# Filling node blocks to single steps, with a three-bank running sum copied out at every step

**Profile.** The page is one execution under the profiler, slowest core; times in us unless marked ns, Lnnn a source line. Parts: engine busy times, 40 slices in busy tenths (PEclk is TensorE's granted clock), DMA queues, the critical chain, the costliest instruction groups (busy, mean ns, idle before and its releaser), DMA issues. The chain is left out here.

```text
span 6315.1 us, 82743 instructions
## 1 busy us (share of the span) xinstructions
PE 4885.5 (77%) x20462; PEld 2871.8 (45%) x20462; DVE 4285.6 (68%) x15028; ACT 2167.6 (34%) x5836; POOL 4037.2 (64%) x4498
## 2 busy tenths in 40 slices
PE   7888888678778877877787745777777777777778
PEld 4533333333333333333333323665656566565656
DVE  6699999677777777777777744555555555555555
ACT  2278887233333333333333311222222222222223
POOL 2389997566666666666666646666666666666662
PEclk9999999898999999899999977888888888888889
DMA  3200000677777777777777744444444444444441
GB/s 73 64 5 1 1 1 1 176 209 205 208 208 206 207 205 209 205 207 206 207 205 206 206 129 117 118 121 115 119 116 121 117 120 118 116 121 116 119 118 50
DMA packets 331644, 848.19 MB, mean 134 GB/s; under 512 B 75165, under 2 KB 105167, under 8 KB 331187
## 3 DMA queue, kind: packets, MB, share of 16 engines
q0 software_dynamic: 219136, 683.92, 39.0%
q1 hardware_dynamic: 109763, 158.20, 8.7%
q10 hardware_dynamic: 2288, 0.79, 0.1%
HBM read 816.28 MB, written 26.36 MB: 133 GB/s over the span
## 5 line engine op out<-in xcount | busy, mean ns | idle before, releaser
L1371 POOL DMA_INDIRECT out_rows<-table,shared_node_of x1712 | 1631.4, 953 | 938.2 <-issue 440.7
L1126 POOL DMA_INDIRECT heads_rows<-table,shared_node_of x1712 | 1621.8, 947 | 950.3 <-issue 512.0
L1300 PE MATMUL heads_banks<-heads_rows,heads_hot 128*128 128x512 f32 x3424 | 1840.4, 669 | 4.3 <-DVE heads_rows L1182 2.6
L1516 PE MATMUL out_banks<-out_rows,out_hot 128*128 128x256 f32 x3424 | 1161.6, 432 | 120.7 <-issue 57.9
L1182 DVE TENSOR_TENSOR heads_rows<-heads_rows,heads_ps_k 128x512 f32<-128x512 f32 x1712 | 1158.2, 677 | 8.6 <-remote 3.8
L1248 ACT ACTIVATE sums<-heads_banks x856 | 505.5, 598 | 1611.9 <-PE heads_banks L1300 790.7
L1516 PEld LDWEIGHTS out_banks<-out_rows,out_hot 128*128 128x128 f32 x3424 | 736.1, 219 | 293.9 <-issue 104.5
L1300 PEld LDWEIGHTS heads_banks<-heads_rows,heads_hot 128*128 128x128 f32 x3424 | 630.3, 205 | 522.5 <-issue 475.7
L1421 DVE TENSOR_TENSOR late_sums<-out_banks,late_sums 128x256 f32 x856 | 356.9, 417 | 599.6 <-remote 451.2
L2053 PE MATMUL moe_ps_y<-late_w,moe_hidden 128*125 128x256 f32 x1600 | 567.4, 443 | 247.2 <-issue 103.9
L579 POOL TENSOR_SCALAR sort_plain_lane<-sort_lanes_h,sort_place 125x128 f16<-125x128 f16 x990 | 692.4, 712 | 61.8 <-ACT sort_by_lane L884 27.5
(11 more groups left out here) (347 smaller groups left out, 6025.1 us busy)
## 6 DMA issues: line engine op xcount, KB each, us to landing
heads_lanes<-lane_rows SPq DMA_DIRECT2D x214, 256.0 KB
out_lanes<-lane_rows SPq DMA_DIRECT2D x214, 256.0 KB
heads_rows<-table,shared_node_of POOLq DMA_INDIRECT x1712
out_rows<-table,shared_node_of POOLq DMA_INDIRECT x1712
table<-proj_rows SPq DMA_DIRECT2D x50, 227.5 KB
table<-mid_rows SPq DMA_DIRECT2D x50, 113.8 KB
sort_member<-in_x SPq DMA_DIRECT2D x5, 1120.0 KB
moe_x_raw<-in_x SPq DMA_DIRECT2D x50, 112.0 KB
```

Source lines behind the costliest of these rows:

```text
L1126: nc.gpsimd.indirect_dma_start(out=rows[:, g % RING, j, :], out_offset=None, in_=table[:, :], in_offset=bass.IndirectOffsetOnAxis(ap=node_ ...
L1300: ins = nc.tensor.matmul(banks[:, bass.ds(info[r], width)], hot[:, g % HOTS, j, :], rows[:, g % RING, j, 0:width], start=False, stop=True, ...
L1371: nc.gpsimd.indirect_dma_start(out=rows[:, g % RING, j, :], out_offset=None, in_=table[:, :], in_offset=bass.IndirectOffsetOnAxis(ap=node_ ...
L1516: ins = nc.tensor.matmul(banks[:, g % BANKS, j // RUN, :], hot[:, g % HOTS, j, :], rows[:, g % RING, j, 0:FEAT], start=j % RUN == 0, stop= ...
```

**Timings so far.**

- median of 3 runs: 6316.76 us
- the profiled execution: time, span: 6317.11 us, 6315.1 us
- TensorE busy (matmul): 4885.5 us, 77%
- VectorE busy: 4285.6 us, 68%
- GpSimd busy: 4037.2 us, 64%
- ScalarE busy: 2167.6 us, 34%
- TensorE weight load busy: 2871.8 us, 45%

**Task.**

```python
h = x @ W.T + b                                   # 8 heads of 64, then one layer of 256
score = (h @ a[:d])[src] + (h @ a[d:])[dst]
e = jnp.exp(-jax.nn.leaky_relu(score, ALPHA))
h_prime = jax.ops.segment_sum(e[:, None] * h[dst], src, num_segments=N)
h_prime = layernorm(h_prime) * g + beta           # then elu
...
# experts, on the normed result
for e in range(E):
    h = jax.nn.gelu(tokens @ w1[e] + b1[e], approximate=False)
    out = out + combine[:, e:e + 1] * (h @ w2[e] + b2[e])
```

**Change tried.** Blocks are filled to a multiple of one step instead of two. The bound falls to 1664 steps in 416 groups. Both stages now sum a block in one of three banks until the block is done. ScalarE copies the bank out after every step (to the block's place if the step is its last, else to one of two places that nobody reads), and TensorE clears a bank with the zero matmul before every step. In the out stage VectorE's addition is gone. Values loaded to registers, for four groups: heads stage on TensorE from 24 to 48 (16 block numbers, 32 bank numbers) and on ScalarE from 16 to 32; out stage on TensorE from 8 to 48, on ScalarE from 0 to 32, on VectorE from 8 to 0. The score banks of the heads stage go from two to one and the scores are made three groups ahead, not four. `LATE_OUT` goes from 16 to 4 steps, and the out stage's ring of gathered rows from 9 to 8 groups. Three small tiles move to make room.

```diff
-RUN = 2
-PER = GROUP // RUN
-MOST_RUNS = (EDGES + RUN * P * BLOCKS) // (RUN * P)
-MOST_TILES = MOST_RUNS * RUN
+MOST_TILES = (EDGES + P * BLOCKS) // P
...
-HEADS_RING, OUT_RING = 6, 9
+HEADS_RING, OUT_RING = 6, 8
...
-ADDED_LATE = 2
-LATE_OUT = LATE + (ADDED_LATE + 1) * GROUP
+LATE_OUT = LATE
...
@@ aggregate_heads, ScalarE
                 for j in range(GROUP):
-                    step, run, r = g * GROUP + j, g * PER + j // RUN, j // RUN
-                    if j % RUN == RUN - 1:
-                        bank, place = info[r], info[PER + r]
-                        act.wait_ge(s["summed"], run + 1)
-                        nc.scalar.activation(sums_of[:, bass.ds(place * width, width)], banks[:, bass.ds(bank, width)], ACT.Copy)\
-                            .then_inc(s["taken"], 1)
+                    step, bank, place = g * GROUP + j, info[j], info[GROUP + j]
+                    act.wait_ge(s["summed"], step + 1)
+                    nc.scalar.activation(sums_of[:, bass.ds(place * width, width)], banks[:, bass.ds(bank, width)], ACT.Copy)\
+                        .then_inc(s["taken"], 1)
                     if j == 1 and g + AHEAD < GROUPS:
                         make_weight(g + AHEAD)
@@ aggregate_heads, TensorE
+            def source_scores(g):
+                if g % IDS == 0:
+                    first, count = g * GROUP, min(IDS, GROUPS - g) * GROUP
+                    _, found = nc.values_load_multi_w_load_instructions(
+                        step_info[0:1, first:first + count], engines=(mybir.EngineType.PE,), min_val=0, max_val=BLOCKS - 1,
+                        skip_runtime_bounds_check_because="the sort writes them within bounds")
+                    blocks["now"] = [nc.s_assert_within(v, 0, BLOCKS - 1, skip_runtime_bounds_check_because="a block") for v in found]
                 pe.wait_ge(s["turn_made"], g + 1)
-                if g >= SCORE_BANKS:
-                    pe.wait_ge(s["reduced"], g - SCORE_BANKS + 1)
+                if g:
+                    pe.wait_ge(s["reduced"], g)
...
+            def bank_info(g):
+                _, found = nc.values_load_multi_w_load_instructions(
+                    step_info[64:65, g * 2 * GROUP:(g + 1) * 2 * GROUP], engines=(mybir.EngineType.PE,), min_val=0,
                     max_val=(SUM_BANKS - 1) * 512, skip_runtime_bounds_check_because="the sort writes them within bounds")
                 return found
...
             for g in range(GROUPS):
-                ahead = g + SCORE_AHEAD < GROUPS
-                info = values((g + SCORE_AHEAD) * 3 * PER, (3 if ahead else 2) * PER)
+                info = bank_info(g)
                 pe.wait_ge(s["hot_made"], g + 1)
                 for j in range(GROUP):
-                    step, run, r = g * GROUP + j, g * PER + j // RUN, j // RUN
-                    if j % RUN == 0:
-                        if run >= SUM_BANKS - 1:
-                            pe.wait_ge(s["taken"], run - SUM_BANKS + 2)
-                        nc.tensor.matmul(banks[:, bass.ds(info[PER + r], 2)], zeros[:, :], zeros[:, 0:2],
-                                         start=True, stop=True, skip_group_check=True)
+                    step = g * GROUP + j
+                    if step >= SUM_BANKS - 1:
+                        pe.wait_ge(s["taken"], step - SUM_BANKS + 2)
+                    nc.tensor.matmul(banks[:, bass.ds(info[GROUP + j], 2)], zeros[:, :], zeros[:, 0:2],
+                                     start=True, stop=True, skip_group_check=True)
                     pe.wait_ge(s["ready"], step + 1)
-                    ins = nc.tensor.matmul(banks[:, bass.ds(info[r], width)], hot[:, g % HOTS, j, :], rows[:, g % RING, j, 0:width],
-                                           start=False, stop=True, skip_group_check=True)
-                    if j % RUN == RUN - 1:
-                        ins.then_inc(s["summed"], 1)
+                    nc.tensor.matmul(banks[:, bass.ds(info[j], width)], hot[:, g % HOTS, j, :], rows[:, g % RING, j, 0:width],
+                                     start=False, stop=True, skip_group_check=True).then_inc(s["summed"], 1)
@@ aggregate_out, VectorE
-            def add_run(run):
-                if run % (BATCH * PER) == 0:
-                    places["now"] = block_ids(mybir.EngineType.DVE, run // PER)
-                place = places["now"][run % (BATCH * PER)]
-                dve.wait_ge(s["summed"], base["summed"] + (run // PER + 1) * PER)
-                if run:
-                    dve.wait_ge(s["taken"], base["taken"] + run)
-                here = sums_of[:, bass.ds(place * FEAT, FEAT)]
-                nc.vector.tensor_tensor(here, banks[:, run // PER % BANKS, run % PER, :], here, ALU.add).then_inc(s["taken"], 1)
@@ aggregate_out, ScalarE
+                info = flush_info(g, mybir.EngineType.Activation)
+                for j in range(GROUP):
+                    step, bank, place = g * GROUP + j, info[j], info[GROUP + j]
+                    act.wait_ge(s["summed"], base["summed"] + step + 1)
+                    nc.scalar.activation(sums_of[:, bass.ds(place * FEAT, FEAT)], banks[:, bass.ds(bank, FEAT)], ACT.Copy)\
+                        .then_inc(s["taken"], 1)
+                    if j == 1 and g + AHEAD < GROUPS:
+                        make_weight(g + AHEAD)
+                    extra.upto(step)
@@ aggregate_out, TensorE
             for g in range(GROUPS):
-                if g >= BANKS:
-                    pe.wait_ge(s["taken"], base["taken"] + (g - BANKS + 1) * PER)
+                info = bank_info(g)
                 for j in range(GROUP):
                     step = g * GROUP + j
+                    if step >= SUM_BANKS - 1:
+                        pe.wait_ge(s["taken"], base["taken"] + step - SUM_BANKS + 2)
+                    nc.tensor.matmul(banks[:, bass.ds(info[GROUP + j], 2)], zeros[:, :], zeros[:, 0:2],
+                                     start=True, stop=True, skip_group_check=True)
                     pe.wait_ge(s["ready"], base["ready"] + step + 1)
-                    ins = nc.tensor.matmul(banks[:, g % BANKS, j // RUN, :], hot[:, g % HOTS, j, :], rows[:, g % RING, j, 0:FEAT],
-                                           start=j % RUN == 0, stop=j % RUN == RUN - 1)
-                    if j % RUN == RUN - 1:
-                        ins.then_inc(s["summed"], 1)
+                    nc.tensor.matmul(banks[:, bass.ds(info[j], FEAT)], hot[:, g % HOTS, j, :], rows[:, g % RING, j, 0:FEAT],
+                                     start=False, stop=True, skip_group_check=True).then_inc(s["summed"], 1)
```

More of the change, by code:

```diff
@@ L779, in bank_of @@
                 yield
                 seq.wait()
-                seq.mark(nc.vector.tensor_tensor(turn, turn, block, ALU.add))
+                seq.mark(nc.vector.tensor_tensor(turn_f, turn_f, block, ALU.add))
                 yield
                 seq.wait()
-                for info in infos:
-                    seq.mark(nc.vector.tensor_scalar(info, by_group(turn), 512.0, None, ALU.mult))
-                    yield
+                seq.mark(nc.vector.tensor_scalar(info, by_group(turn_f), 512.0, None, ALU.mult))
@@ L1093, in aggregate_heads @@
         banks = st.ps("banks", [P, SUM_BANKS * 512])
-        SCORE_BANKS = SCORE_AHEAD - AHEAD
-        ps_s = [st.ps(f"ps_s{u}", [P, 512]) for u in range(SCORE_BANKS)]
+        ps_s = st.ps("ps_s", [P, 512])
         ps_k = st.ps("ps_k", [P, 512])
@@ L1279, in values @@
                 return found
-            def block_ids(found):
-                return [nc.s_assert_within(v, 0, BLOCKS - 1, skip_runtime_bounds_check_because="a block") for v in found]
             extra = Beside(*(work() for work in works["tensor"]))
             for g in range(SCORE_AHEAD):
-                source_scores(g, block_ids(values(g * 3 * PER + 2 * PER, PER)))
+                source_scores(g)
             for g in range(GROUPS):
-                ahead = g + SCORE_AHEAD < GROUPS
-                info = values((g + SCORE_AHEAD) * 3 * PER, (3 if ahead else 2) * PER)
+                info = bank_info(g)
@@ L1306, in _ @@
+                    if j == SCORES_BEHIND and g + SCORE_AHEAD < GROUPS:
+                        source_scores(g + SCORE_AHEAD)
                     extra.upto(step)
@@ L1343, in block_ids, with flush_info @@
             return [nc.s_assert_within(v, 0, BLOCKS - 1, skip_runtime_bounds_check_because="a block") for v in found]
+        def flush_info(g, engine):
+            _, found = nc.values_load_multi_w_load_instructions(
+                step_info[32:33, g * 2 * GROUP:(g + 1) * 2 * GROUP], engines=(engine,), min_val=0,
+                max_val=SUM_BANKS * 512, skip_runtime_bounds_check_because="the sort writes them within bounds")
+            bank = [nc.s_assert_within(v, 0, (SUM_BANKS - 1) * 512, skip_runtime_bounds_check_because="a bank") for v in found[0:GROUP]]
+            place = [nc.s_assert_within(v, 0, BLOCKS + NOWHERES - 1, skip_runtime_bounds_check_because="a block or none")
```

(23 more changed lines are left out.)

176 lines of the change are left out of this document (75 added, 101 removed).

**Effect.** Slower: a run takes 5.3% more time than it did.

The changed kernel took 6644.99 us (median of 9 runs, 6640.38 to 6688.49) against 6318.46 us for the kernel before (10 runs, 6303.66 to 6322.93). The ratio is 1.0532, with a 95% interval of [1.0514, 1.0551]: slower by 5.3%. The profiled execution has a span of 6653.2 us, against 6315.1 us.

What follows compares the result with a forecast made beforehand. TensorE's instruction stream was taken to set the pace, with ScalarE's copy behind it. 6317 - 107 (steps) + 369 (loads) + 140 (copies) = 6719, less about 110 for overlap and VectorE: 6610 us, range 6400 to 6860.

Steps and rivals of the forecast that it cites:

- TensorE sets the pace: Both stages: TensorE is the busiest engine, 1849.57 of 2340 and 1858.19 of 2480 us, with ScalarE's copy behind it.
- The 48 steps give back 71 + 36 us: 48 of 1712 steps removed: 71 us back in heads at 1.47 us each, 36 us in out, counted half.
- The register loads cost 138 + 231 us: More values loaded on TensorE, 0.15 us each: of 374 us in heads and 624 in out, 37% shows, 138 and 231.
- The copies cost 70 + 70 us: Other pieces on ScalarE now stall TensorE: half the earlier 141.5 us copy wait added in heads, as much in out.
- The zero matmuls cost little: The extra zero matmuls on TensorE: little of them was expected to be seen; no time of their own in the sum.
- VectorE's freed 357 us: VectorE loses 357 us of additions, which were not what TensorE mostly waited for.
- 110 us were taken off the sum: About 110 us off because load and copy terms overlap and VectorE runs further ahead in the out stage.
- The way to the other side: Loads and copies hide behind TensorE's work; only 48 steps and VectorE's 357 us count: about 6210 us; faster 0.09.

**Why the prediction was right in its number and half wrong in its reasons.**

The forecast was 6610 us (6400 to 6860) and slower by all odds; it came to 6645 us. The main cause is that TensorE and ScalarE now hand a bank over and back at every step: ScalarE copies after every step, and TensorE may be only two steps ahead of it, in a queue where ScalarE has other work. Four measurements show it. In a kernel with fixed bank numbers, one more step of room took the heads stage from 2593 to 2524 us at the same granted clock and with the same instructions. With fixed bank numbers and a copy only after every second step, as before the change, it was at 2468 us, with all zero matmuls still there. With fixed bank numbers and banks shared by pairs of steps, so that TensorE could run further ahead, the out stage went from 2672 to 2538 us with not one matmul or copy less. With the experts' Gelus replaced by the identity, so that ScalarE switched no tables, it went from 2778 to 2627 us. In the last two the granted clock rose by 0.02 as well, which can account for at most some 60 us of each.

In heads this is 125 of the 139 us that were lost against the shorter list of steps. In the out stage it isn't everything: of the 341 us lost there, fixed banks took off 106, more room for TensorE then 134, leaving out the zero matmuls then 33, and 68 stayed. In another order the shares would be others.

**TensorE sets the pace.** Held only in part. In heads the hand-over to ScalarE does: with fixed bank numbers, and so without their loads and register addresses, TensorE had 72 us less work and the stage stayed at its 2595 us (2593), while the wait for the copy grew from 261 to 368 us. Leaving out the 1664 zero matmuls didn't shorten it either (2607 us). The granted clock was lower in both, 0.91 and 0.90 instead of 0.93, which can hide up to 57 and 87 us of a gain; so the proof for heads is the step of room at an equal clock. In the out stage TensorE's own instructions count too.

**The 48 steps give back 71 + 36 us.** Right in kind. In heads 71 us are expected from 2527 us and 59 us showed once the copies were halved. In the out stage nothing else could be taken away cleanly enough to see it.

**The register loads cost 138 + 231 us.** Wrong in size and in its working, and it was the largest term. Idle time of 1.2 us beside each load of block numbers was read as the price of the load, 0.15 us a number, and multiplied; one of those 153 idle times was 36.2 us long and belongs to no such price. The load's own record is 591 ns for eight numbers. With 321 more loads in the out stage, the kernel before took 1.0004 [0.9994, 1.0013] of its time, and the idle time at the loads was 194.9 us where it had been 185.1. In heads TensorE's load records didn't grow with the change but fell, from 497 to 402 us, and fixing the banks didn't shorten the stage. In the changed kernel's out stage they are 361 us instead of 63, and taking 246 us of them away together with the register addresses of the banks gave 106 us, so loads and addresses together cost about that and not 231. Halving the number of load instructions there changed nothing (a ratio of 1.0558 against 1.0532), but each then fetched twice the numbers and lasted 1104 instead of 591 ns, so this doesn't say what a load costs in the changed kernel.

**The copies cost 70 + 70 us.** The mechanism was right, that every other piece on ScalarE now stalls TensorE; the size was too small, about a half. It was set by halving the wait of before, where a run of two steps gave room. It measured 125 us in heads by halving the copies. For the out stage there is 134 us by giving room and 151 us by taking the table switches out; these two overlap and are not to be added. The experts' work, which the change leaves as it was, holds ScalarE 4.16 us at a time, 100 times, and two steps of the out stage last 2 x 2778 / 1664 = 3.3 us; the prediction looked at the mean wait and not at this longest block. It also counted register loads on TensorE alone: ScalarE's queue now has 416 loads with a median of 547 ns in each stage, between the copies, and no run took these away. On the tables the Trainium skill, ScalarE: Activation LUTs, in the section What ACT_TABLE_LOAD costs, gives about 1283 ns for a table load, and the trace agrees with 1.28 us. It adds about 1380 ns of drain for each switch, which this trace doesn't show: the load starts 0.02 us after the last copy or Gelu.

**The zero matmuls cost little.** Not settled for heads, where the stage without them was no shorter but had the lower clock; wrong in the out stage: without them it was 96 us shorter at the same clock, 58 ns each. Where pairs of steps shared a bank they were worth 33 us.

**VectorE's freed 357 us** was called mostly off the path, and then 110 us were taken off the sum for it and for terms that overlap. No run tested VectorE by itself, but nothing speaks against the first half. Its busy time in the out stage fell by 290 us, and the stage still grew by 271 us.

So the sum came out by luck in good part: a term of 369 us for loads, of which at most about 106 us showed, stood in for copies that were undersized by half, for the zero matmuls, and for the register addresses, which weren't in the sum. Each address goes with a register instruction of 37 ns in the queue of TensorE's weight loads, 133 us of them for the banks of the out stage. How the 106 us divide between these and the loads stays open. The way to the other side, loads and copies hidden and 6210 us, fails on the copies.

What stays open: with fixed banks, pairs and no zero matmuls the out stage was at 2505 us, 68 us over the 2437 us that the step count promises. TensorE waits there 131 us for the experts' Gelus, 8 us before the change; ScalarE now carries 1664 copies and 416 register loads beside them. That these are the reason wasn't tried. Nor were the other parts of the change tried by themselves: the ring of 8 groups of gathered rows instead of 9, and the experts' work that starts 12 steps earlier. The single score bank and the scores made three groups ahead can cost little, as the heads stage came within 12 us of its promise with both in place.

**What to carry to other kernels.**

When a result is handed from TensorE to ScalarE and back at every step, compare the longest block of other work in ScalarE's queue with the time that the other engine may run ahead, not one copy with one matmul: a copy of 0.38 us looked cheap, behind 4.16 us of table switches and Gelus it wasn't. In the heads stage half the hand-overs, or one more step of room, gave back time where taking instructions away from the other engine didn't. Don't price an instruction by the idle time recorded beside it before a run with more or fewer of them has moved the time, and see in that run's own records that it took away what it was meant to: half as many loads of twice the length is the same load. And read the granted clock beside every stage that you compare.

**What the runs showed of the hardware.**

- A load of eight numbers from on-chip memory into TensorE's registers lasts 591 ns in its queue and one of sixteen 1104 ns, yet in the kernel before 321 more loads of eight moved the time by 0.04%, within its interval of [0.9994, 1.0013]: there they hide behind matmuls. Whether they do in the changed kernel isn't shown.
- An address from a register comes with an instruction of its own in the same queue, 37 ns for each of the 3328 sum and zero matmuls of the out stage; with fixed addresses it is gone.
- A bf16 matmul of two columns, with its own weight load and register address, cost 58 ns in the out stage (96 us for 1664), not the 178 ns that its row shows.
- A switch of ScalarE to the Gelu's table and back, with four Gelus of 250 columns between, held it for 4.1 us (1.28 + 1.55 + 1.28).
- Busy time of TensorE misleads where instructions follow one another closely. These are the sum matmuls of the out stage in the changed kernel, then in the one without zero matmuls (shortest, median and longest ns):

```profile
L1514 PE MATMUL out_banks<-out_rows,out_hot x3328: 379/462/791, 3813.8 to 6591.7; 128*128 128x256 f32 x196
```

```profile
L1510 PE MATMUL out_banks<-out_rows,out_hot x3328: 377/379/794, 3824.4 to 6506.4; 128*128 128x256 f32 x196
```

The same work shows a median of 462 ns beside a zero matmul and of 379 ns without one, so the median record grows by 83 ns and the mean by 37 ns (497 and 460 ns); without the zero matmuls the busy time of the stage fell by 197 us and the stage by 96 us.
